# Plane fits of 8x8 blocks with the coefficients as per-partition scalars, and edits at the stage borders

## The edit

The fits go by block: for each channel and block one instruction makes a1*p1 + p3 over 64 elements (into PSUM), another adds a2*p2, with the coefficients read as per-partition scalars from SBUF. These are 128 instructions of 64 elements a chunk where there were 24 of 512 or 1024. The two halves of a chunk are now its two channels. The copy of the coefficients to PSUM is gone. The largest difference is spread by a matmul; the first chunk is scaled, and both of its products made, on VectorE; one extreme and the flatness test come after the first fits; GpSimd's products begin when the geometry is done. ScalarE rounds the first channel before it scales the next raw chunk. The last chunk's second miss is on VectorE, the selection of chunk 6 stands between the fits of chunk 7, and the last stores go on two queues. Stage A's first loads go on two queues without waiting for the memsets; stage B's last stores go on two queues.

```diff
@@ stage A
+            for n in range(3):            # ScalarE; SyncE loads the halves (1,)
+                load_halves(act, n, (0,))
...
+                if at == UNITS + ALONE - 1:
+                    for r in range(XR):
+                        sp.wait_ge(d_stored[r], 16 * ((UNITS - 1) // XR))
+                    load_channels(sp, dd, raw, 0, raw_in)
...
-            pool.wait_ge(gmax_ready, 1)
-            pool.partition_all_reduce(gmax[:, 1:2], gmax[:, 0:1], 128, bass.bass_isa.ReduceOp.max) \
-                .then_inc(gmax_ready, 1)
-            pool.wait_ge(gmax_ready, 2)
...
+            pe.wait_ge(gmax_ready, 2)
+            pe.matmul(ps[0][:, 0, 0:128], ones[:, :], diag[:, :], start=True, stop=True).then_inc(gmax_spread, 1)
...
+            v.tensor_scalar(diag[:, :], ident[:, :], gmax[:, 0:1], None, ALU.mult).then_inc(gmax_ready, 1)
...
+            v.tensor_reduce(gmax[:, 1:2], ps[0][:, 0, 0:128], AX.X, ALU.max).then_inc(scales_ready, 1)
@@ stage Q, GpSimd
-            pool.wait_ge(base_ready, 1)
-            product(0, 1)
+            pool.wait_ge(geo_ready, 1)
             chunks(step)
@@ stage Q, ScalarE
             def step(n, r):
+                round_fit(n, r, 0)
                 if n + 2 < NCH:
                     scale_raw(n + 2)
...
+                round_fit(n, r, 1)
+                square(n, 0)
+                if n + 2 < NCH:
+                    quantise_raw(n + 2)
+                square(n, 1)
@@ stage Q, VectorE
-                if n >= 1:
-                    dve.wait_ge(fit_ready, 2 * n)
-                then(v.tensor_copy(coef_p, coef[:, :, :, :]))
...
-            def fits(n, r, half):
+            def fits(n, r, c):
...
-                for k in range(BLK // 2 * half, BLK // 2 * (half + 1), 2):
...
-                    for out, a in ((f, 0), (second[:, :, :], 1)):
-                        for row in range(2):
...
-                            v.tensor_tensor(o, given.broadcast_to(shape), p.broadcast_to(shape),
-                                            ALU.mult).then_inc(chain, 1)
...
-                    tt(f, f, second[:, :, :], ALU.add)
-                    last = v.tensor_tensor(cells(f), cells(f), by_block(coef_p[:, 2, :, :], 2), ALU.add)
+                def first(j):
+                    for k in range(8):
+                        b = 8 * j + k
+                        v.tensor_scalar(second[:, j % 2, k, :, :], at(base[:, :, :], 0, b), coef[:, 0, c, b:b + 1],
+                                        coef[:, 2, c, b:b + 1], ALU.mult, ALU.add).then_inc(chain, 1)
...
+                def other(j):
+                    dve.wait_ge(chain, made[j])
+                    for k in range(8):
+                        b = 8 * j + k
+                        last = v.scalar_tensor_tensor(at(fit[:, r, :, :], c, b), at(base[:, :, :], 1, b),
+                                                      coef[:, 1, c, b:b + 1], second[:, j % 2, k, :, :],
+                                                      ALU.mult, ALU.add)
...
             def step(n, r):
                 fits(n, r, 0)
+                if n == LAST:
+                    select(n - 1, (n - 1) % 3)
                 fits(n, r, 1)
-                if n >= 1:
+                if n == 0:
+                    extremes(1)
+                    flatness()
+                elif n < LAST:
                     select(n - 1, (n - 1) % 3)
...
+            dve.wait_ge(raw_in, 128)
+            v.tensor_scalar(raw[:, :, :], raw[:, :, :], inv, magic, ALU.mult, ALU.add).then_inc(scaled, 1)
...
-            first_product()
-            flatness()
+            first_products()
+            extremes(0)
             coefficients(0)
@@ stage B, SyncE: the stores of half 0 in the last three steps
+                if at >= n_units:
+                    store(sp, 0, s - 3, at - 3)
```

More of the change, by code:

```diff
@@ L88, in conv, with build_phase_a @@
     return last
-def build_phase_a(nc, x, weights_d, bias_d, mask_d, x2, dd, consts, gmax, raw, raw_in):
+def build_phase_a(nc, x, weights_d, bias_d, mask_d, x2, dd, consts, scales, raw, raw_in):
     groups = x.shape[0] // GROUP
@@ L95, in build_phase_a @@
     weights, bias, mask, mbias, zeros = consts
+    ident, ident_r, q = scales
     XR = 4
@@ L112, in build_phase_a @@
         unit_max = sb("unit_max", [128, groups * (UNITS - 1)])
+        gmax = sb("gmax", [128, 2])
+        ones = sb("ones", [128, 128])
+        diag = sb("diag", [128, 128])
         ps = [ctx.enter_context(nc.psum_tensor(f"ps{k}", [128, 2, W], F32)) for k in range(4)]
@@ L121, in build_phase_a @@
         load_begun = sem("load_begun")
+        table_loaded = sem("table_loaded")
         conv_done = [sem(f"conv_done{k}") for k in range(4)]
@@ L132, in build_phase_a @@
         max_ready = sem("max_ready")
+        ident_ready = sem("ident_ready")
         gmax_ready = sem("gmax_ready")
+        gmax_spread = sem("gmax_spread")
+        scales_ready = sem("scales_ready")
         block = ctx.enter_context(nc.Block())
-        N_READY = 16
+        N_READY = 15
         def steps(eng, step):
@@ L142, in place, with load_halves @@
             return at // UNITS, at % UNITS
+        def load_halves(eng, n, us):
+            for u in us:
+                for p in range(2):
+                    for v in range(2):
+                        q = 64 * u + 32 * p
+                        eng.dma_start(x_rows[q:q + 32, n, v, MIDDLE], pair_rows(x, 0, u, v, 2 * n + p)) \
+                            .then_inc(x_in[n], 16)
         @block.sync
@@ L179, in _ @@
             for n in range(3):
-                load(n, n)
+                load_halves(sp, n, (1,))
             def step(s, at, _):
@@ L189, in _ @@
             steps(sp, step)
-            for r in range(XR):
-                sp.wait_ge(d_stored[r], 16 * ((UNITS - 1) // XR))
-            load_channels(sp, dd, raw, 0, raw_in)
             n_stored = n_units - groups
@@ L199, in _ @@
             pool.memset(zeros[:, :, :], 0.0).then_inc(ready, 1)
-            pool.memset(y_seam[:, :, :, :], 0.0).then_inc(ready, 1)
+            pool.memset(y_seam[:, 0, :, :], 0.0).then_inc(ready, 1)
             pool.memset(ow[:, :, :, OFF - 1:OFF], 0.0).then_inc(ready, 1)
-            pool.memset(h_seam[0][:, :, :, :], 0.0).then_inc(ready, 1)
-            pool.memset(h_seam[1][:, :, :, :], 0.0).then_inc(ready, 1)
+            for t in (y_seam[:, 1:2, :, :], h_seam[0], h_seam[1]):
+                pool.memset(t[:, :, :, OFF - 1:OFF + W + 1:W + 1], 0.0).then_inc(ready, 1)
             pool.memset(x_seam[:, :, :, OFF - 1:OFF + W + 1:W + 1], 0.0).then_inc(ready, 1)
+            pool.memset(ident[:, :], 0.0).then_inc(ident_ready, 1)
+            pool.memset(ones[:, :], 1.0).then_inc(ident_ready, 1)
             pool.wait_ge(ready, N_READY)
@@ L237, in _ @@
                 input_seam(n, n, 1)
+            pool.wait_ge(ident_ready, 2)
+            pool.affine_select(out=ident[:, :], in_=ident[:, :], compare_op=ALU.not_equal, fill=1.0,
+                               base=0, pattern=[[-1, 128]], channel_multiplier=1).then_inc(ident_ready, 1)
             def step(s, at, quot):
@@ L289, in _ @@
             steps(pe, step)
+            pe.wait_ge(h_ready[0], 2 * n_units)
+            pe.wait_ge(gmax_ready, 2)
+            pe.matmul(ps[0][:, 0, 0:128], ones[:, :], diag[:, :], start=True, stop=True).then_inc(gmax_spread, 1)
         @block.scalar
         def _(act):
+            for n in range(3):
+                load_halves(act, n, (0,))
             act.wait_ge(ready, N_READY)
+            nc.scalar.activation(bias[:, N_CONV:N_CONV + 1], bias[:, 0:1], ACT.Relu).then_inc(table_loaded, 1)
             def relu(k, n, at):
@@ L326, in _ @@
             steps(act, step)
+            act.wait_ge(ident_ready, 3)
+            nc.scalar.activation(ident_r[:, :], ident[:, :], ACT.Copy).then_inc(ident_ready, 1)
         @block.vector
@@ L332, in _ @@
                 v.memset(t[:, :, :, OFF - 1:OFF + W + 1:W + 1], 0.0).then_inc(ready, 1)
-            for k in range(2):
-                v.memset(h_rows[k][:, :, :, MIDDLE], 0.0).then_inc(ready, 1)
             dve.wait_ge(params_in, 48)
@@ L390, in _, with build_phase_q @@
             v.tensor_reduce(gmax[:, 0:1], unit_max[:, :], AX.X, ALU.max).then_inc(gmax_ready, 1)
-            dve.wait_ge(gmax_ready, 2)
-def build_phase_q(nc, dd, rr, gmax, raw, raw_in):
+            dve.wait_ge(gmax_ready, 1)
+            dve.wait_ge(ident_ready, 3)
+            v.tensor_scalar(diag[:, :], ident[:, :], gmax[:, 0:1], None, ALU.mult).then_inc(gmax_ready, 1)
+            v.memset(q[:, 4:5], MAGIC).then_inc(scales_ready, 1)
+            dve.wait_ge(gmax_spread, 1)
+            v.tensor_reduce(gmax[:, 1:2], ps[0][:, 0, 0:128], AX.X, ALU.max).then_inc(scales_ready, 1)
+            dve.wait_ge(scales_ready, 2)
+            v.tensor_scalar(q[:, 0:1], gmax[:, 1:2], float(2.0**0.5), None, ALU.mult).then_inc(scales_ready, 1)
+            dve.wait_ge(scales_ready, 3)
```

(195 more changed lines are left out.)

17 lines of the change are left out of this document (1 added, 16 removed).

## The computation

```python
x = conv_block(x, L0 weights)   # conv3x3(relu(conv3x3(x) + b1)) + b2 + x, on 8 x 16 x 512 x 512
x = conv_block(x, L1 weights)
x = L2(x)                       # below
x = conv_block(x, L3 weights)

# L2; x_left is x moved one column to the right
xc = x - x_left;  In_max = abs(xc).max();  x1 = round(xc / lsb(In_max)) * lsb(In_max)
d1 = 8x8 blocks of image 0 of x1          # per block: 16 channels x 64 pixels
a_base = (channel 0, channel 1, ones)     # 3 x 64
p = inv(a_base @ a_base.T) @ a_base @ d   # 3 coefficients for each channel
r1 = quantised(a_base.T @ p)
rr = where(sum((d1 - r1)**2) <= 10, r1, d1); flat blocks keep d1
return rr + x_left
```

## Baseline

| what | value |
|---|---|
| time, median of 3 (lowest, highest) | 4438.17 us (4435.18, 4439.7) |
| the profiled execution: its time, its span | 4433.28 us, 4431.5 us |
| busy PE, DVE, ACT, POOL | 4208.4, 3605.8, 2345.1, 2557.1 us |
| VectorE, idle for the moment sums of TensorE, 2800 to 3060 us | 23.6 us in 6 waits |
| VectorE, fits of chunk 7 begin | at 3009.27 us |
| stage Q ends, VectorE's first instruction of stage B | at 3062.01 us |

### Profiler output for the unedited kernel

The page is one execution under the profiler, slowest core; times in us unless marked ns, Lnnn a source line. Parts: engine busy times, 40 slices in busy tenths (PEclk is TensorE's granted clock), DMA queues, the critical chain, the costliest instruction groups (busy, mean ns, idle before and its releaser), DMA issues. The chain is left out here.

```text
span 4431.5 us, 183640 instructions
## 1 busy us (share of the span) xinstructions
PE 4208.4 (95%) x74464; PEld 2030.6 (46%) x74464; DVE 3605.8 (81%) x4256; ACT 2345.1 (53%) x2130; POOL 2557.1 (58%) x3384
## 2 busy tenths in 40 slices
PE   7999999999999999999999996575999999999998
PEld 2344444467764445555555662232443333444333
DVE  5777777777777777777777776886999999999998
ACT  4555555555555555555555553453666666666664
POOL 3444444444444444444444443673999998999998
PEclk9999999999999999999999997797999999999999
DMA  4555555555555555555555553345777777777776
GB/s 137 164 163 167 167 165 163 167 167 165 163 166 164 152 151 153 154 152 151 153 154 152 150 155 81 86 104 144 251 251 256 251 250 248 251 252 253 253 251 183
DMA packets 439978, 793.38 MB, mean 179 GB/s; under 512 B 103088, under 2 KB 135856, under 8 KB 439856
## 3 DMA queue, kind: packets, MB, share of 16 engines
q1 hardware_dynamic: 324784, 521.95, 39.1%
q0 software_dynamic: 115072, 269.68, 21.5%
HBM read 352.92 MB, written 301.99 MB: 148 GB/s over the span
## 5 line engine op out<-in xcount | busy, mean ns | idle before, releaser
L85 PE MATMUL ps<-h_rows,weights 64*32 64x512 f32 x12288 | 1452.9, 590 | 8.9 <-DVE h_seam L344 8.9
L85 PE MATMUL ps<-h_seam,weights 64*32 64x512 f32 x12288 | 1449.2, 590 | 0.0
L841 POOL DMA_DIRECT2D out<-ow_b x2048 | 1217.2, 601 | 143.0 <-issue 75.1
L344 DVE COPY h_seam<-h_rows 32x1024 f32<-32x1024 f32 x1032 | 706.2, 684 | 611.5 <-ACT h_rows L308 595.3
L218 POOL TENSOR_TENSOR dw<-ow 128x1024 f32<-128x1024 f32 x256 | 483.5, 1889 | 1220.2 <-DVE ow L361 1220.2
L308 ACT ACTIVATE h_rows<-ps,bias_t 128x1024 f32<-128x1024 f32 x508 | 565.8, 1114 | 819.1 <-PE ps L85 795.6
L85 PEld LDWEIGHTS ps<-h_rows,weights 64*32 64x32 f32 x12288 | 569.1, 106 | 626.6 <-issue 570.1
L231 POOL DMA_DIRECT2D x_seam<-x_rows x1030 | 637.1, 624 | 351.3 <-DMA x_rows<-x_in 327.4
L85 PE MATMUL ps<-x_seam,weights 64*32 64x512 f32 x6192 | 734.6, 591 | 26.5 <-DMA x_seam<-x_rows 18.4
L85 PE MATMUL ps_b<-x_seam_b,weights 64*32 64x512 f32 x6192 | 725.6, 589 | 31.5 <-DVE x_seam_b L980 30.2
L85 PE MATMUL ps<-x_rows,weights 64*32 64x512 f32 x6192 | 732.6, 591 | 0.0
(11 more groups left out here) (105 smaller groups left out, 5756.6 us busy)
## 6 DMA issues: line engine op xcount, KB each, us to landing
x_seam<-x_rows POOLq DMA_DIRECT2D x1030, 128.0 KB, 2.8
x_rows<-x_in SPq DMA_DIRECT2D x2048, 64.0 KB, 2.3
layer_rows<-ow SPq DMA_DIRECT2D x256, 512.0 KB, 3.2
left<-layer_rows SPq DMA_DIRECT2D x256, 512.0 KB, 4.1
out<-ow_b POOLq DMA_DIRECT2D x2048, 64.0 KB, 2.7
fit<-layer_rows SPq DMA_DIRECT2D x512, 128.0 KB, 3.9
layer_differences<-dw SPq DMA_DIRECT2D x128, 128.0 KB, 2.9
raw<-layer_differences SPq DMA_DIRECT2D x64, 256.0 KB, 5.7
```

The lines of the kernel that those rows point to most:

```text
L85: last = pe.matmul(ps[32 * c:32 * c + 32, a, :], weights[64 * a:64 * a + 64, k, p, kw, :], src[64 * a:64 * a + 64, e, OFF - 1 + kw:OFF - 1 ...
L344: v.tensor_copy(seam[q:q + 32, slot, :, MIDDLE], rows[q:q + 32, r, :, MIDDLE]).then_inc(done, 1)
L841: eng.dma_start(pair_rows(out, g, u, v, m + p), ow[q:q + 32, slot, v, :]) \
```

## Measured

New time over old: 1.0038, so close to no change.

The changed kernel takes 4455.14 us (median of 7 runs, 4453.09 to 4456.84) against 4438.17 us: 1.0038 times the time before, 95% interval 1.0027 to 1.005. It is slower by 17.0 us.

The account below looks back on a forecast made before the run. The prediction took VectorE to set most of stage Q, with the convolutions hardly changing. Border -25, fits +34, idling -20 and unsized parts -14 summed to -25 us, so 4413 us, 8 times in 10 between 4357 and 4458.

Parts of the forecast that it names:

- The border into the fits: Reduced maximum to first fit: matmul, unheld geometry and VectorE products save 32 us, moved extreme and flatness return 7: -25.
- The fits: Fit instructions on VectorE: one scalar read exposed in each, 24.4 us a chunk against 19.7; +34 us over eight chunks.
- The idling absorbed: VectorE's 23.6 us of idling for moment sums in the fits mostly absorbed, also by ScalarE's new order: -20 us.
- What could not be sized: First loads, last selection and last stores, not sizable from the profile rows, put at -14 us.
- this way to a slower end: Fits: two scalars cost two exposed reads, 28.5 us a chunk, no idling absorbed; about 4466 us; slower overall 0.26.
- Its other half: Fits on VectorE: a scalar read contending with GpSimd's products would also end slower; no size or own chance given.
- faster case: Fits: scalar reads hide behind the instruction ahead, 16.4 us a chunk, about 4360 us; no own chance given.

## Looking back

### Why the prediction was wrong

The main cause: the fits by block keep VectorE busy for 233.3 us where the broadcast fits took 160.3, and VectorE sets the pace of this stage; with the broadcast fits put back alone the kernel took 4385.52 us in place of 4455.14. The scalar reads account for more than this whole difference of 73 us: of the 233.3 us, 92.8 are three scalar reads of 60.4 ns for each of 512 blocks and channels, for with constants in their place the same instructions took 140.5 us and the kernel 4370.32. All the other edits together gain 50.7 us. Against the 4436.2 us that the kernel before took beside those runs that makes +18.9; against 4438.17 us it is +17.0.

Point by point, the forecast of -25 us, 4413 us:

- The border into the fits, -32 with +7 given back: it measured -30.2, and the extreme and the flatness test came to 9.3, so -21 for -25. The matmul freed 13 us, where about 12 were supposed. The geometry was held up as supposed: its two instructions took 5.56 and 8.77 us beside GpSimd's products and 0.20 and 0.19 us once these waited. That leaves 3.2 us for scaling and the first products on VectorE, where 6 were supposed. The 9.3 holds one more such case, a subtraction of 2.33 us for 0.23, told below.
- The fits, +34: here the forecast failed. The step was "I take about one such addition as exposed in each, 191 ns, 24.4 us a chunk". The price of a read, 63 ns by the difference of two groups, was right (60.4 measured), and so was the 128 ns of a plain instruction in a row (127 with constants). But an instruction with two scalars pays two reads: its busy time per instruction fell from 257 to 196 and 136 ns as its scalars were made constants one at a time. That is 29.2 us a chunk for 24.4. The fit groups came out at +73, less 2.6 for the seven copies dropped inside the stretch: +70 in place of +34, and this step alone turns the sign.
- The idling absorbed, -20: right. The 23.6 us that VectorE waited for TensorE's moment sums are gone. With the broadcast fits put back only 0.4 us of them were left, so the other edits remove them and not only the longer fits; which of them, no run separates.
- What could not be sized, -14: too much. The new first loads brought the first result 8.0 us sooner, of which 1.1 were left at the end of the convolutions ahead of the fit; the tail of the fit stage gave 4.1, but the selection moved between the last fits cost 5.8 ahead of it; the last convolutions gave 6.0, all of it behind their last result, where the stores on two queues act (9.5 us to the end for 16.4). Together -5.4.

-30.2 + 9.3 + 73 - 2.6 - 23.6 - 5.4 = +20.5 of the 21.7 us between the spans; the rest is small gaps.

The time lies in the range because the forecast named this way to a slower end: two exposed reads, 255 and 191 ns, 28.5 us a chunk, 4466 us. That is nearly what came for the fits (257 and 199 ns, 29.2 us). Its nearness to 4455 is partly luck: it supposed that no idling was absorbed, where 23.6 us were, and the other terms came out some 16 us worse than it had them (fits 3, border 4, the edits that could not be sized 9). Its other half, a scalar read that contends with GpSimd, doesn't occur: the instructions take the same time beside GpSimd's products as without them.

The forecast's faster case, reads hidden behind the instruction ahead, was put at about 4360 us, but its own terms give -25 - 30 - 20 - 14, about 4349 us, which lies below the range. It did not come: every read showed whole.

The Trainium skill, "VectorE: DVE Perf Modes", section "The TRN2 errata — SBUF-src ops pay a fixed extra latency per instruction", says that each small tile pays the fixed part again and advises tiles of 512 elements or more. By that rule the loss would be the size; this case's runs don't show that, for with constants the 64-element instructions (140.5 us) beat those of 1024 elements (156.4 us), since they handle half as many elements. Its row for VectorE, 58 cycles and one per element at 0.96 GHz from SBUF to SBUF, gives an estimate of 127 ns for 64 elements. The run with constants shows 127 ns for the instruction that had two scalars, although it writes to PSUM (2.03 us for 16). For a PSUM source the row has 120 cycles in place of 58, an estimate of 192 ns; the other instruction, which reads one input from PSUM, took 139 ns with a constant (71.0 us for 512), so there the measurement differs. The row has no term for a scalar read.

### What to carry to other kernels

Price an instruction by what it reads, not by its elements alone: a per-partition scalar has a price of its own for each scalar and each instruction (here 60 ns, as much as 58 elements, for plain instructions of 64 and 1024 elements differ by 1221 - 222 ns, 1.04 ns an element), and it shows in the trace of before as the difference between two groups of equal size with and without one. Take it as exposed, every one of them, until a row shows it hidden; many small instructions with scalars pay only where each covers enough elements. An estimate from the groups here: a pair of fit instructions costs 456 ns for a block of 64 elements, of which 133 grow with the elements, and the broadcast fits cost 305 ns a block, all of which grows, so that the two break even near 120 elements a block; no run tested it. And when a change bundles edits, put back the one that acts most often first: here the kernel with that one put back was 1.1% faster than the kernel before.

### What the runs showed of the hardware beyond that

GpSimd held up three VectorE instructions, two in the kernel before and one in the changed one, whose operands all lie in SBUF until its own instruction ended. GpSimd's timeline in the kernel before, then in the changed one:

```profile
2728.79 13.10 POOL L471 TENSOR_TENSOR prod<-d,base 128x4096 f32<-128x4096 f32 x1 [8.03 <-ACT d L536]
2748.35 17.66 POOL L471 TENSOR_TENSOR prod<-d,base 128x4096 f32<-128x4096 f32 x2 [6.46 <-ACT d L536]
```

```profile
2778.57 4.54 POOL L531 TENSOR_TENSOR miss<-d,fit_q 128x2048 f32<-128x2048 f32 x1 [9.92 <-ACT fit_q L563]
```

Before, the two products that begin at 2748.35 end at 2757.2 (half of the 17.66 us) and 2766.01 us; the two held geometry instructions end at 2757.25 and 2766.05. After, the miss ends at 2783.11 us and a subtraction of two SBUF tiles, begun at 2780.86 and lasting 2.33 us, at 2783.19; in the kernel before the same subtraction lasted 0.23 us. The first of the held instructions has one SBUF tensor and a constant, so it isn't two inputs alone. It also went the other way: GpSimd's first product, 13.10 us where the next two took 8.8 each, began 0.05 us behind a VectorE product of two SBUF tiles that took 4.42 us from 2728.74. Not every instruction was held: VectorE's reduction of one SBUF tile took 4.41 us beside a GpSimd product and 4.42 with GpSimd idle. The Trainium skill, "SBUF — State Buffer", section "SBUF: two separate sides", says that VectorE in a two-port mode or with two SBUF inputs and GpSimd take a shared pair of ports whole, instruction by instruction; the ends above agree. That scalar operands from SBUF don't take part is shown by the fit instructions with two scalars, 334 to 350 ns throughout, beside GpSimd or not.
